# A token mixer's first attention: sixteen subtractions on GpSimd, a running sum in two halves, and another order on ScalarE

**Profile.** The page is one execution under the profiler, slowest core; times in us unless marked ns, Lnnn a source line. Parts: engine busy times, 40 slices in busy tenths (PEclk is TensorE's granted clock), DMA queues, the critical chain, the costliest instruction groups (busy, mean ns, idle before and its releaser), DMA issues.

```text
span 849.9 us, 17925 instructions
## 1 busy us (share of the span) xinstructions
PE 713.9 (84%) x5382; PEld 586.4 (69%) x5382; DVE 689.5 (81%) x2175; ACT 557.6 (66%) x1300; POOL 178.9 (21%) x243
## 2 busy tenths in 40 slices
PE   7999873787778788777778899999888989879997
PEld 5887663676677777667665677777665666568887
DVE  4777578999999999989886778888756888878884
ACT  2667456888988989988933666666645666635442
POOL 2112101111111111221213121111114555500000
PEclk8999985899988989998789999999978999969998
DMA  4405000001100000000021000000000000000001
GB/s 148 151 25 211 3 9 6 3 8 9 8 7 7 7 7 6 6 6 3 4 59 38 2 1 0 0 0 0 1 1 1 0 0 1 1 1 2 0 0 50
DMA packets 55670, 16.80 MB, mean 20 GB/s; under 512 B 51344, under 2 KB 53520, under 8 KB 54864
## 3 DMA queue, kind: packets, MB, share of 16 engines
q1 hardware_dynamic: 55632, 16.34, 8.2%
HBM read 6.89 MB, written 1.05 MB: 9 GB/s over the span
## 4 chain that ended last, share of the span: by engine, by line
PE 40%; DVE 25%; issue 11%; ACT 9%; POOL 2%; DVEq 1%; ACTq 0%; POOLq 0%
DVE Ex L918 8%; PE psum L709 5%; PE psum L1071 3%; ACT Ex L806 3%; PE psum L1664 3%; PE psum L1089 3%; PE psum L1138 3%; PE psum L737 3%; DVE least L939 2%; DVE S L909 2%; DVE Z L936 2%; PE psum L1389 2%; DVE Hd L1792 2%; PE psum L1104 2%; PE psum L1408 2%
## 5 line engine op out<-in xcount | busy, mean ns | idle before, releaser
L709 PE MATMUL psum<-QK,Qd 128*128 (+12 forms) x512 | 101.4, 358 | 30.0 <-DVE top L909 30.0
L709 PEld LDWEIGHTS psum<-QK,Qd 128*128 128x128 f32 x512 | 94.2, 236 | 41.6 <-DVE top L909 29.8
L881 POOL TENSOR_TENSOR S<-Z,top 128x16 f32<-128x16 f32 (+3 forms) x128 | 62.6, 526 | 273.4 <-DVE top L942 273.4
L737 PE MATMUL psum<-PT,Vm 128*128 128x128 f32 (+1 forms) x512 | 95.2, 343 | 5.5 <-ACT PT L842 3.2
L806 ACT ACTIVATE Ex<-S,top 128x256 f32<-128x256 f32 (+15 forms) x256 | 80.2, 396 | 16.4 <-DVE top L909 16.2
L737 PEld LDWEIGHTS psum<-PT,Vm 128*128 128x128 f32 x512 | 79.0, 200 | 12.3 <-issue 4.8
L816 ACT ACTIVATE Ex<-Ex,scale 128x256 f32<-128x256 f32 (+15 forms) x256 | 78.1, 398 | 11.3 <-DVE Ex L928 11.3
L909 DVE CUSTOM_DVE_ANT_0 S<-psum,causal 128x256 f32<-128x256 f32 (+15 forms) x256 | 61.5, 295 | 21.4 <-PE psum L709 18.3
L918 DVE TENSOR_TENSOR_SCAN Ex<-tables_sb,Ex 128x2176 f32<-128x2176 f32 x16 | 75.1, 4692 | 3.0 <-ACT Ex L806 2.8
L721 PE MATMUL psum<-W,S 128*128 128x128 f32 x384 | 58.0, 312 | 8.3 <-DVE S L952 8.1
L842 ACT ACTIVATE PT<-psum 128x1024 f32<-128x1024 f32 x48 | 48.4, 1017 | 17.8 <-PE psum L721 17.1
(11 more groups left out here) (276 smaller groups left out, 1723.8 us busy)
## 6 DMA issues: line engine op xcount, KB each, us to landing
tables_sb<-tables SPq DMA_DIRECT2D x1, 2176.0 KB, 8.3
chunks<-x_chunks SPq DMA_DIRECT2D x16, 128.5 KB, 2.1
Qd<-S SPq DMA_DIRECT2D x2, 1024.0 KB, 4.9
Vm<-S SPq DMA_DIRECT2D x2, 1024.0 KB, 4.6
Qd<-QK SPq DMA_DIRECT2D x128, 8.0 KB
W<-weights SPq DMA_DIRECT2D x1, 1842.0 KB, 12.5
Vm<-V SPq DMA_DIRECT2D x32, 32.0 KB, 2.3
out<-h_all SPq DMA_DIRECT2D x1, 768.0 KB, 3.6
```

What stands on the lines that cost most here:

```text
L709: last = t_.matmul(psum[:, (u * NB + n) % 2, at:at + SPAN[j]], Qd[:, u, j].rearrange("p h q -> p (h q)"), QK[:, bass.ds(b * ROWS, SPAN[j]) ...
L737: last = t_.matmul(psum[:, 6 + u, kb * P:ROWS], vm[kb], mine, start=(h == 0 and kb == 0), stop=(h == H - 1 and kb == 0), skip_group_check= ...
L881: return g.tensor_tensor(shifted_to[:, mine, keys], scores_of[:, mine, keys], bcast(least_of[:, mine, None], [P, len(rows), len(columns) * ...
```

**Timings so far.**

- time, median of 3: 847.26 us (847.05 to 851.98)
- profiled execution, its time: 852.05 us
- its span: 849.9 us
- VectorE busy over the span: 689.5 us (81%)
- TensorE busy: 713.9 us (84%)
- ScalarE busy: 557.6 us (66%)
- GpSimd busy: 178.9 us (21%)
- 200 to 300 us, inside the attention: VectorE, ScalarE, TensorE, GpSimd: 94.47, 90.57, 79.94, 19.54 us

**Computes.**

```python
scores = jnp.einsum('bhqd,bhkd->bhqk', q, k) / jnp.sqrt(jnp.float32(dk))
mask = jnp.tril(jnp.ones((s, s), bool))
p_ = jax.nn.softmax(jnp.where(mask, scores, -1e+32), axis=-1) * mask
distcum = jnp.cumsum(p_, axis=-1)
disttotal = p_.sum(-1, keepdims=True)
pos = jnp.abs(idx[:, None] - idx[None, :]).astype(jnp.float32)
dist = jax.lax.stop_gradient(jnp.sqrt(jnp.clip((disttotal - distcum) * pos, 0.0)))
gamma = -jax.nn.softplus(gammas)[None]
total_effect = jnp.clip(jnp.exp(dist * gamma), 1e-05, 100000.0)
scores = jnp.where(mask, scores * total_effect, -1e+32)
p = jax.nn.softmax(scores, axis=-1)
p = p.at[:, :, 0, :].set(0.0)
out = jnp.einsum('bhqk,bhkd->bhqd', p, v)
return out.transpose(0, 2, 1, 3).reshape(b, s, d) @ out_w.T + out_b
```

**Change tried.** The eight subtractions for the short blocks move from VectorE (`shifted_scores`, gone) to the head of GpSimd's step, as `tensor_tensor` with a broadcast minimum. The blocks are shared out over the banks anew, so that the first eight in order fill the first half of the packed columns; the running sum becomes two scans, one a half, the first of which waits for the first eight exponentials only. On ScalarE the effects of b follow the exponentials of b+1 directly, and the inverse sums of b-2 come behind two of the three thirds of the copies of b-1.

```diff
--- before.py
+++ after.py
@@ -39,7 +39,7 @@
 NQ = ROWS // QB
 SPAN = [QB * (j + 1) for j in range(NQ)]
 
-BANKS = [[15, 14, 0], [13, 12, 4], [11, 10, 8], [9, 7, 6, 5], [3, 2, 1]]
+BANKS = [[15, 14, 0], [13, 12, 3], [2, 1, 11, 10], [9, 8, 7], [4, 5, 6]]
 IN_BANK = {j: sum(SPAN[k] for k in bank[:bank.index(j)]) for bank in BANKS for j in bank}
 ORDER = [j for bank in BANKS for j in bank]
 
@@ -666,7 +666,7 @@
             BANK_KQ, BANK_VO, BANK_XB, BANK_X, BANK_KQ_FX, BANK_VO_W, BANK_MIX = 7, 3, 3, 2, 4, 6, 4
             y_ready1 = Signal("dist_ready")
             s_ready, top_ready = Signal("s_ready", NB), Signal("top_ready", NB)
-            e_ready, log_ready, root_ready, te_ready, y_used = Signal("e_ready"), Signal("log_ready"), Signal("root_ready"), Signal("te_ready", 2), Signal("effects_used")
+            e_first, e_ready, log_ready, root_ready, te_ready, y_used = Signal("e_first"), Signal("e_ready"), Signal("log_ready"), Signal("root_ready"), Signal("te_ready", 2), Signal("effects_used")
             s2_ready, s2_mid, s2_short, t_ready, p_ready = Signal("s2_ready"), Signal("s2_mid"), Signal("s2_short"), Signal("t_ready", 3), Signal("p_ready", 3)
             pv_ready, inv_ready, o_ready, y_done, h_added = Signal("pv_ready"), Signal("inv_ready"), Signal("o_ready"), Signal("proj_ready"), Signal("attn_h_added")
             scale_steps, shift_steps, log_steps = sem("attn_scale_steps"), sem("attn_shift_steps"), sem("attn_log_steps")
@@ -806,6 +806,8 @@
                             last = a.activation(
                                 Ex[:, u, OFF[j]:OFF[j] + SPAN[j]], S[:, u, OFF[j]:OFF[j] + SPAN[j]], ACT.Exp,
                                 bias=top1[:, u, k:k + 1], scale=-1.0)
+                            if k == HALF - 1:
+                                last.then_inc(e_first.sem, 1)
                     last.then_inc(e_ready.sem, 1)
 
                 def roots(b, u):
@@ -846,14 +848,14 @@
                         roots(b, u)
                     if there(1):
                         exponentials(b + 1, 1 - u)
+                    if there(0):
+                        effects(b, u)
+                    if there(-1):
+                        probabilities(b - 1, 1 - u, (0, 1))
                     if there(-2):
                         inverse_sums(b - 2, u)
                     if there(-1):
-                        probabilities(b - 1, 1 - u, (0,))
-                    if there(0):
-                        effects(b, u)
-                    if there(-1):
-                        probabilities(b - 1, 1 - u, (1, 2))
+                        probabilities(b - 1, 1 - u, (2,))
                 act.wait_ge(prepared, 2)
                 a.activation(out_wb[0:D], w("out_w"), ACT.Copy)
                 a.activation(out_wb[D:D + 1], w("out_b")[D:D + 1], ACT.Copy).then_inc(prepared, 1)
@@ -885,6 +887,11 @@
                     pool.wait_ge(y_used.sem, y_used.done(b))
                     pool.wait_ge(t_ready.sem, t_ready.done(b, before=1))
                     wait_apart(pool)
+                    for j in range(HALF):
+                        at = OFF[j] // QB
+                        last = g.tensor_tensor(S2[:, WIDE_OFF[j]:WIDE_OFF[j] + SPAN[j]], Z[:, OFF[j]:OFF[j] + SPAN[j]],
+                                               bcast(top2[:, at:at + 1], [P, SPAN[j]]), ALU.subtract)
+                    last.then_inc(s2_short.sem, 1)
                     shift(range(HALF, NQ), range(0, HALF + 1))
                     for first, signal in ((HALF, s2_mid), (LONG, s2_ready)):
                         if first == LONG:
@@ -912,12 +919,12 @@
                         last.then_inc(top_ready.sem, 1)
 
                 def running_sums(b, u):
-                    st = Steps(dve, scale_steps, 2, b)
-                    dve.wait_ge(e_ready.sem, e_ready.done(b))
-                    dve.wait_ge(root_ready.sem, root_ready.done(b, before=2))
-                    st.link(v.tensor_tensor_scan(
-                        Ex[:, u, 0:PACKED][:, ::-1], no_reset[:, ::-1], Ex[:, u, 0:PACKED][:, ::-1],
-                        0.0, ALU.mult, ALU.add))
+                    st = Steps(dve, scale_steps, 3, b)
+                    for part, ready in zip(PARTS, (e_first, e_ready)):
+                        dve.wait_ge(ready.sem, ready.done(b))
+                        sums = Ex[:, u, part][:, ::-1]
+                        st.step(v.tensor_tensor_scan(sums, no_reset[:, part][:, ::-1], sums, 0.0, ALU.mult, ALU.add))
+                    st.wait()
 
                     v.reciprocal(scale[:, u, 0:HALF], Ex[:, u, 0:OFF[HALF] + 1:PAIR])
                     st.link(v.reciprocal(scale[:, u, HALF:], Ex[:, u, OFF[0]:OFF[HALF - 1] + 1:OFF[0]]))
@@ -929,7 +936,6 @@
 
                 def scaled_scores(b, u):
                     st = Steps(dve, shift_steps, 4, b)
-                    dve.wait_ge(s2_short.sem, s2_short.done(b, before=1))
                     dve.wait_ge(s2_ready.sem, s2_ready.done(b, before=1))
                     for n, part in enumerate(PARTS):
                         dve.wait_ge(te_ready.sem, te_ready.done(b, n))
@@ -943,18 +949,6 @@
                                          ALU.add, ALU.min).then_inc(y_used.sem, 1)
                     st.end()
 
-                def shifted_scores(b, u):
-                    dve.wait_ge(y_used.sem, y_used.done(b))
-                    dve.wait_ge(t_ready.sem, t_ready.done(b, 0, before=1))
-
-                    def shift(j):
-                        at = OFF[j] // QB
-                        return v.tensor_scalar(S2[:, WIDE_OFF[j]:WIDE_OFF[j] + SPAN[j]], Z[:, OFF[j]:OFF[j] + SPAN[j]],
-                                               top2[:, at:at + 1], None, ALU.subtract)
-
-                    for j in range(HALF):
-                        shift(j).then_inc(s2_short.sem, 1) if j == HALF - 1 else shift(j)
-
                 def heads_outputs(b, u):
                     dve.wait_ge(inv_ready.sem, inv_ready.done(b))
                     dve.wait_ge(y_done.sem, y_done.done(b, before=2))
@@ -970,8 +964,6 @@
                         scaled_scores(b - 1, 1 - u)
                     if there(1):
                         masked_scores(b + 1, 1 - u)
-                    if there(-1):
-                        shifted_scores(b - 1, 1 - u)
                     if there(1):
                         running_sums(b + 1, 1 - u)
                     if there(-2):
@@ -2007,7 +1999,7 @@
             @block.vector
             def _(dve):
                 st = Steps(dve, ln_steps)
-                attn, masked, scaled, shifted, running_sums, distances, heads_outputs, added, \
+                attn, masked, scaled, running_sums, distances, heads_outputs, added, \
                     keep_small, keep_wide, keep_mix = attn_vector(dve)
                 ffn, ffn_prepare, ffn_norm, ffn_top, ffn_sums, ffn_attention, ffn_ow, ffn_added, ffn_measured = ffn_vector(dve)
                 win, win_norm, win_biased, win_sums, win_added, win_measured, win_heads = win_vector(dve)
@@ -2023,7 +2015,6 @@
                 scaled(0, 0)
                 keep_mix()
                 masked(2, 0)
-                shifted(0, 0)
                 running_sums(2, 0)
                 distances(2, 0)
                 turns(dve, attn, 2, B - 2)
@@ -2032,13 +2023,11 @@
                 measure(st, EARLY)
                 variances(dve, EARLY)
                 ffn_prepare()
-                shifted(B - 2, 0)
                 heads_outputs(B - 3, 1)
                 row_factors(dve, st, 0, EARLY)
                 ffn_norm(0, 0)
                 scaled(B - 1, 1)
                 added(B - 3, 1)
-                shifted(B - 1, 1)
                 ffn_norm(1, 1)
                 measure(st, range(4, 9))
                 heads_outputs(B - 2, 0)
```

More of the change, by code:

```diff
@@ L1009, in keep_mix @@
                                   psum[0:D1, BANK_MIX:BANK_MIX + 2, 0:HP * D1]).then_inc(fw_vector, 1)
-                return step, masked_scores, scaled_scores, shifted_scores, running_sums, distances, heads_outputs, added, \
+                return step, masked_scores, scaled_scores, running_sums, distances, heads_outputs, added, \
                     keep_small, keep_wide, keep_mix
-            signals = [y_ready1, s_ready, top_ready, e_ready, log_ready, root_ready, te_ready, y_used, s2_ready, s2_mid,
+            signals = [y_ready1, s_ready, top_ready, e_first, e_ready, log_ready, root_ready, te_ready, y_used, s2_ready, s2_mid,
                        s2_short, t_ready, p_ready, pv_ready, inv_ready, o_ready, y_done, h_added]
```

**Forecast.** VectorE was taken to bound the steady turns, with little slack on ScalarE. A net 1.4 us over thirteen turns gives +18 us, less 2 at the start: 864 us, range 848 to 874.

**After the run.** Run time went up by 2.6%.

The changed kernel takes 868.72 us (median of 4, 867.17 to 875.49), the kernel before 847.15 us: a ratio of 1.0257, 95% interval 1.0221 to 1.0293. It is slower by about 22 us. The two profiled executions differ by less, 865.3 against 849.9 us of span, since the one of before was at the high end of its runs (852.05 us).

What follows compares the result with a forecast made beforehand.

Steps and rivals of the forecast that it cites:

- The inverse sums were forecast to end 7.0 us behind the exponentials: ScalarE, steady turn: exponentials end about 287.9; effects 4.1 us, two thirds of copies 1.97, inverse activations 0.85, ending at 294.9.
- VectorE was forecast to stall 3.2 us for them: VectorE before the head outputs: wants the inverse sums at 291.7, gets them at 294.9, so stalls 3.2 us a turn.
- The net was forecast as 1.4 us a turn: Steady turn of the first attention: 3.2 - 1.4 = 1.8 us slower, taken as 1.4 as TensorE waits between banks may shrink.
- The prediction named one path: VectorE: head outputs stand ahead of distances, on which next roots, scaled scores and masking hang, so the stall stays in the turn.
- the 1.43 us of the eight short subtractions: VectorE, each steady turn: moving these subtractions to GpSimd takes 1.43 us off VectorE.
- Effects earlier on ScalarE were forecast to give nothing back: ScalarE's new order: effects come earlier but gain nothing, since VectorE shows no wait for them.
- The transposes were forecast not to wait for GpSimd: GpSimd, idle most of the turn, starts the subtractions before VectorE finishes masking the next batch, so transposes should not wait.
- The scan in two halves was forecast to gain about 2 us in the first batches: VectorE's running sum: one more start, overlap with the exponentials; only the first batches gain, about 2 us in all.
- The sum: Whole kernel: thirteen turns with both sides give +18 us, less 2 at the start, for about 864 us.

**Why the prediction was nearly right, and where its sum missed.**

**The main cause, shown.** The kernel became slower, 847.15 to 868.72 us, because of ScalarE's new order. It delivers the inverse sums (the two small instructions whose result VectorE needs to normalise a batch's head outputs) about 7 us behind its exponentials, later than VectorE wants them, and it puts the effects ahead of the first copy of transposed scores out of PSUM. The new order alone, in the kernel before, gave 872.0 us; everything else without the new order gave 836.9 us. With the inverse sums alone put back to their old place the changed kernel took 849.9 us. So, taken in this order, the early effects cost 13.0 us and the late inverse sums a further 18.9 us, of which the turns of the loop make 12.1, and the rest of the change would have gained 10 us.

**The inverse sums were forecast to end 7.0 us behind the exponentials.** Right: 271.24 to 277.97, 6.7 us. The durations read from the kernel before carried over because ScalarE works these instructions without a gap.

**VectorE was forecast to stall 3.2 us for them.** Direction and place right, size too large: 2.15 to 2.61 us in a steady turn, 27.1 us over twelve. The inverse sums came 0.3 us earlier than forecast and VectorE later. Its scan, one of 4.69 us before, became two of 4.9 to 5.3 us together, beside GpSimd's subtractions. In a kernel whose VectorE waits next, those up to 0.6 us cost nothing.

**The net was forecast as 1.4 us a turn: 1.8 us, less something for shorter waits of VectorE for TensorE's scores.** Measured: 1.60 us (19.69 to 21.29). The deduction was wrong. VectorE's waits for scores did not shrink but grew, from 10.2 to 17.3 us over the twelve turns.

**What stood in no step: the second path.** The prediction named one path from the late inverse sums into the turn: head outputs, distances, and all that hangs on them. A second one is as long: head outputs, projection, last third of the transposes, last copy, next roots, all in the fixed orders of TensorE and ScalarE. ScalarE waited 3.4 us a turn for that copy. With the projection moved behind the transposes this wait was all but gone and the turn stayed at 21.20 us; with the head outputs moved behind the distances it stayed at 21.02 us, the wait for the copy unchanged. Either path alone gives nearly the whole turn. Both begin at the head outputs, which the late inverse sums hold.

**Where the 1.43 us of the eight short subtractions went.** The prediction let VectorE arrive earlier by them and stall longer by as much, so that they cancel in the net. That is what happened: with ScalarE's new order alone VectorE did the subtractions itself and waited 1.46 us instead of 2.15 to 2.61 us, and the turn was 21.07 us. The saving shortened VectorE's work ahead of a wait and nothing else. With ScalarE's old order the same move was worth 13.6 us (850.5 to 836.9 us).

**Effects earlier on ScalarE were forecast to give nothing back.** They also take, which the prediction put at nothing: 13.0 us, with the inverse sums in their old place. The first copy empties the PSUM banks that the last third of the transposes needs. Behind the effects it comes 4.1 us later, TensorE waits 1.60 us for the banks, and ScalarE then 1.14 us for TensorE.

**The transposes were forecast not to wait for GpSimd.** Right for the first two thirds, whose copies start without a wait directly behind the effects. The last third waits for the head outputs instead.

**The scan in two halves was forecast to gain about 2 us in the first batches.** The new banks and the split alone gave 850.5 us, a ratio of 1.0024 (1.0000 to 1.0048), so no gain. From the setup of VectorE's tables (at 99.33 before, at 96.93 after) to the first head output the changed kernel took 74.8 us, the kernel before 75.7 us: 0.9 us.

**The sum, and its luck.** 864 us was forecast as 18 us for thirteen turns less 2 for the start, on 847 us; the measured difference is 21.6 us. The two profiled executions differ by 15.4 us: +19.2 for twelve turns, -3.4 for the last three outputs, -3.3 ahead of the first and +2.8 behind the last. That the net of a turn came close, 1.4 forecast and 1.60 measured, is in part luck, for both of its terms were too large and the errors cancel. The saving was set at 1.43 us a turn, and without the new order on ScalarE the turn fell by only 0.47 us (19.69 to 19.22). The new order was set at 2.8 us (3.2 less 0.4) and cost 2.07 us (19.22 to 21.29), half of it, 1.06 us, through the early effects that the prediction left out (19.22 to 20.28).

**What to carry to other kernels.**

Before moving an instruction on an engine with a little slack, compare how early its result is with how far it moves: the inverse sums were 3.6 us early, and moved from 1.6 to 6.7 us behind the exponentials. Then follow every path that starts at the instruction that uses the result, and look at which buffer the instructions that are passed on the way empty. Two loops of almost equal length hide each other, so cutting one shows little. A gain ahead of a wait is not lost, only hidden. A mixed change should be timed in its parts, as here one part was worth 10 us (847.2 to 836.9) and the other cost 32 (836.9 to 868.7).

**What the runs showed of the hardware.**

**A scan on VectorE and small subtractions on GpSimd hold each other up.** GpSimd's eight subtractions for the long blocks take 3.91 us in the kernel before, where they run beside VectorE's masking, and 8.24 us in the changed kernel, where they run into the scan. Timeline of the changed kernel, GpSimd and VectorE:

```profile
267.46 8.24 POOL L883 TENSOR_TENSOR S<-Z,top 128x1152 f32<-128x1152 f32 x8
...
269.98 2.43 POOL L883 TENSOR_TENSOR S<-Z,top 128x16 f32<-128x16 f32 x1
...
269.97 5.30 DVE L926 TENSOR_TENSOR_SCAN Ex<-tables_sb,Ex 128x1088 f32<-128x1088 f32 x2
```

One subtraction of 16 columns took 2.43 us, where such a one takes 0.22 us on average in the kernel before: as long as the half of the scan that began with it. A second one, started at 272.95, took 2.33 us beside the other half. The two scans took 5.30 us, against 4.74 us in the first turn of the same kernel, where GpSimd did no such work. The Trainium skill, page "SBUF — State Buffer", section "Who interferes with whom", says that a VectorE instruction with two inputs in SBUF contends with a GpSimd instruction that reads SBUF, and calls the contention for the shared ports an exclusive lock. The scan has two such inputs, and the trace agrees: a subtraction of 16 columns lasted 2.43 us, as long as the half scan beside it (2.42 us). In the changed kernel with ScalarE's old order it depended on the turn: in one GpSimd took 3.91 us and the scans 4.75 us, in the next 8.14 and 4.79 us.

**TensorE ran at half its clock behind the longer wait.** Windows of the changed kernel, then of the changed kernel with ScalarE's old order, then of the kernel before (busy time of PE, PEld, DVE, ACT and POOL, then the granted clock):

```profile
278.50:281.40 2.90, 2.83 (x13) 2.86 (x14) 2.90 (x3) 0.00 (x0) 0.00 (x0) 0.50 0.10 9
```

```profile
285.40:287.00 1.60, 1.55 (x13) 1.57 (x14) 1.60 (x1) 1.57 (x3) 0.00 (x0) 1.00 0.11 10
```

```profile
254.10:257.10 3.00, 2.86 (x13) 2.89 (x14) 3.00 (x3) 2.00 (x4) 0.00 (x0) 0.50 0.12 11
```

The projections in the second and third window, from TensorE's timelines:

```profile
285.45 0.63 PE L747 MATMUL psum<-out_wb,oT 128*128 128x64 f32 x4 [2.14 <-DVE oT L955]
```

```profile
254.24 1.09 PE L747 MATMUL psum<-out_wb,oT 128*128 128x64 f32 x4 [3.37 <-DVE oT L961]
```

Behind 4.94 us without work TensorE was granted 0.50 of its clock, 1.2 of 2.4 GHz, and the projection and the last transposes took 1.09 and 1.92 us. In the second window, behind 2.14 us without work, it was granted 1.00, and the same instructions took 0.63 and 1.04 us. The half clock is not new, though. In the kernel before TensorE stood without work for 3.37 us ahead of most projections, and some of these ran at 0.50, as in the third window, and some at 1.00. From the start of the projection to the end of the last transposes the twelve turns took 2.73 us on average in the changed kernel, 2.35 us in the kernel before and 1.82 us with ScalarE's old order. So the path that begins with the wait is longer by a further 0.4 us a turn than before, and by 0.9 us than with the old order. No run took that alone away, so its share of the 21.6 us is argued, not shown.
